# A graph layer on one core: row scaling and splitting dealt out anew among three engines, and count windows and row groups issued slot by slot

## What was changed

Scaling moves from ScalarE to VectorE (chunks 0, 1, 3, 5, 7) and GpSimd (chunks 2, 4, 6). The high halves move from VectorE to ScalarE, the low halves from VectorE to GpSimd. The chunks are cut differently: the first is seven blocks and not four, the last three. In the second block windows are issued one in every slot, `keep_counts` follows them, groups may stand in odd slots, and the smallest distance of two groups is three slots and not four.

```diff
@@ -29,8 +29,9 @@
 PAD_ID = 8191
 PARTS = 3
 HALVES = 2
-X_CHUNKS = ((0, 4), (4, 11), (11, 18), (18, 25), (25, 32), (32, 39), (39, 45), (45, 49))
+X_CHUNKS = ((0, 7), (7, 14), (14, 21), (21, 28), (28, 35), (35, 42), (42, 46), (46, 49))
 STAGE = 3
+Y_ON_POOL = (2, 4, 6)
 HT = 16
 HI_COLS = 50
 HI_RING = 6
@@ -128,8 +129,8 @@
         s_hist = sem("s_hist"); s_histall = sem("s_histall"); s_deg = sem("s_deg"); s_sqrt = sem("s_sqrt")
         s_iotab = sem("s_iotab"); s_iotap = sem("s_iotap"); s_lowp = sem("s_lowp")
         s_rs = sem("s_rs")
-        s_ya = sem("s_ya"); s_p0 = sem("s_p0"); s_r = sem("s_r"); s_p1 = sem("s_p1"); s_p2 = sem("s_p2")
-        s_high = sem("s_high")
+        s_yv = sem("s_yv"); s_yp = sem("s_yp"); s_p0 = sem("s_p0"); s_r = sem("s_r"); s_p1 = sem("s_p1"); s_p2 = sem("s_p2")
+        s_high = sem("s_high"); s_low = sem("s_low")
         s_differ = sem("s_differ"); s_bits = sem("s_bits"); s_pairs1 = sem("s_pairs1"); s_half = sem("s_half")
         s_step = sem("s_step"); s_steps = sem("s_steps"); s_stepsum = sem("s_stepsum")
         s_below = sem("s_below")
@@ -304,6 +305,17 @@
                             .to_broadcast([P, HT, P // 2, 2]),
                             lo2[:, g * HT:(g + 1) * HT, :].unsqueeze(2).to_broadcast([P, HT, P // 2, 2]), ALU.subtract
                         ).then_inc(s_lowp, 1)
+
+                    pool.wait_ge(s_rs, 1)
+                    for c in Y_ON_POOL:
+                        b0, b1 = X_CHUNKS[c]
+                        for b in range(b0, b1):
+                            last = nc.gpsimd.tensor_scalar(xs[:, b, :], xs[:, b, :], rs[:, b:b + 1], None, ALU.mult)
+                        last.then_inc(s_yp, 1)
+                    for c, (b0, b1) in enumerate(X_CHUNKS):
+                        pool.wait_ge(s_high, c + 1)
+                        nc.gpsimd.tensor_tensor(yp[:, b0:b1, D:HALVES * D], xs[:, b0:b1, :],
+                                                yp[:, b0:b1, 0:D].bitcast(F32), ALU.subtract).then_inc(s_low, 1)
 
                 @block.vector
                 def _(dve):
@@ -455,17 +467,11 @@
 
                     dve.wait_ge(s_rs, 1)
 
-                    def high_half(c):
+                    def scaled(c):
                         b0, b1 = X_CHUNKS[c]
-                        if c == 0:
-                            dve.wait_ge(s_indeg, 1)
-                        nc.vector.tensor_copy(yp[:, b0:b1, 0:D], xs[:, b0:b1, :]).then_inc(s_high, 1)
-
-                    def low_half(c):
-                        b0, b1 = X_CHUNKS[c]
-                        dve.wait_ge(s_high, c + 1)
-                        nc.vector.tensor_tensor(yp[:, b0:b1, D:HALVES * D], xs[:, b0:b1, :],
-                                                yp[:, b0:b1, 0:D].bitcast(F32), ALU.subtract)
+                        for b in range(b0, b1):
+                            last = nc.vector.tensor_scalar(xs[:, b, :], xs[:, b, :], rs[:, b:b + 1], None, ALU.mult)
+                        last.then_inc(s_yv, 1)
 
                     def remainder(c):
                         b0, b1 = X_CHUNKS[c]
@@ -497,12 +503,13 @@
                         nc.vector.tensor_scalar(general[0:1, :], in_ps[0:1, P:P + 1], reached[0:1, 0:1],
                                                 float(2 * E + GROUPS), ALU.add, ALU.not_equal).then_inc(s_flag, 1)
 
+                    scaled(0)
                     for c in range(CHUNKS):
+                        if c + 1 < CHUNKS and c + 1 not in Y_ON_POOL:
+                            scaled(c + 1)
                         remainder(c)
-                        high_half(c)
                         if c >= 1:
                             last_part(c - 1)
-                        low_half(c)
                         if c == 4:
                             in_degrees()
                     last_part(CHUNKS - 1)
@@ -556,17 +563,12 @@
                     act.wait_ge(s_deg, 1)
                     nc.scalar.activation(rtmp[:, :], deg[:, :], ACT.Sqrt).then_inc(s_sqrt, 1)
 
-                    def scaled(c):
-                        b0, b1 = X_CHUNKS[c]
-                        if c == 0:
-                            act.wait_ge(s_rs, 1)
-                        for b in range(b0, b1):
-                            last = nc.scalar.activation(xs[:, b, :], xs[:, b, :], ACT.Copy, scale=rs[:, b:b + 1])
-                        last.then_inc(s_ya, 1)
-
                     def first_part(c):
                         b0, b1 = X_CHUNKS[c]
-                        act.wait_ge(s_ya, c + 1)
+                        if c in Y_ON_POOL:
+                            act.wait_ge(s_yp, Y_ON_POOL.index(c) + 1)
+                        else:
+                            act.wait_ge(s_yv, sum(i not in Y_ON_POOL for i in range(c + 1)))
                         if c >= STAGE:
                             act.wait_ge(s_ystore[c % STAGE], c // STAGE * 16)
                         nc.scalar.copy(stage[:, c % STAGE, 0:b1 - b0, 0:D], xs[:, b0:b1, :]).then_inc(s_p0, 1)
@@ -577,13 +579,20 @@
                         nc.scalar.copy(stage[:, c % STAGE, 0:b1 - b0, D:2 * D], rest[:, c % 2, 0:b1 - b0, :]
                                        ).then_inc(s_p1, 1)
 
-                    scaled(0)
+                    def high_half(c):
+                        b0, b1 = X_CHUNKS[c]
+                        if c == 0:
+                            act.wait_ge(s_indeg, 1)
+                        nc.scalar.copy(yp[:, b0:b1, 0:D], xs[:, b0:b1, :]).then_inc(s_high, 1)
+
                     first_part(0)
                     for c in range(CHUNKS):
                         if c + 1 < CHUNKS:
-                            scaled(c + 1)
                             first_part(c + 1)
                         middle_part(c)
+                        if c >= 1:
+                            high_half(c - 1)
+                    high_half(CHUNKS - 1)
 
                 @block.tensor
                 def _(pe):
@@ -733,7 +742,6 @@
             ACC_AFTER = 3
             SUMS_AFTER = 4
             slots = [FIRST_SLOT + g * SLOTS_A_GROUP[0] // SLOTS_A_GROUP[1] for g in range(GROUPS)]
-            slots = [slot + slot % HOT_WINDOWS for slot in slots]
 
             def group_slot(g):
                 return slots[g]
@@ -755,11 +763,10 @@
                     if at <= slots[g] < at + SUMS_AFTER + 2:
                         slots[g] = at + SUMS_AFTER + 2
                     if g >= 1:
-                        slots[g] = max(slots[g], slots[g - 1] + 2 * HOT_WINDOWS)
+                        slots[g] = max(slots[g], slots[g - 1] + 3)
             assert all(b > a for a, b in zip(slots, slots[1:]))
             gathered_at = [gathered_from(b) for b in range(BG)]
             assert not any(at <= slot < at + SUMS_AFTER + 2 for at in gathered_at for slot in slots)
-            assert not any(slot % HOT_WINDOWS for slot in slots)
 
             group_at = {group_slot(g): g for g in range(GROUPS)}
             hot_at = {(group_slot(g - 1) + 1 if g else 0): g for g in range(GROUPS)}
@@ -888,10 +895,9 @@
                     for Q in range(PAIR_RING):
                         pair_up(Q)
                     for u in range(ALL):
-                        if u % HOT_WINDOWS == 0 and u < WINDOWS:
-                            for w in range(u, u + HOT_WINDOWS):
-                                keep_counts(w)
-                            if u // HOT_WINDOWS + PAIR_RING < BATCHES:
+                        if u < WINDOWS:
+                            keep_counts(u)
+                            if u % HOT_WINDOWS == 1 and u // HOT_WINDOWS + PAIR_RING < BATCHES:
                                 pair_up(u // HOT_WINDOWS + PAIR_RING)
                         for n in ends_due(u, 0):
                             if ends[n][1] != DENSE:
@@ -995,9 +1001,8 @@
                     for u in range(ALL):
                         if u in group_at:
                             group(group_at[u])
-                        if u % HOT_WINDOWS == 0 and u < WINDOWS:
-                            for w in range(u, u + HOT_WINDOWS):
-                                window(w)
+                        if u < WINDOWS:
+                            window(u)
                         if WB <= u < PRODUCTS:
                             product(u)
                         for n in ends_due(u, 1):
```

## What the kernel has to compute

```python
t1 = feat @ W1
msg = t1[src] + feat[src] * feat[dst] @ W2
scale = sqrt(out_deg[src]) * sqrt(out_deg[dst])
agg = segment_sum(msg / scale[:, None], dst, num_segments=n)
embed = where(in_cnt[:, None] > 0, t1 + agg, 0) + b
embed = leaky_relu(embed, 0.01)
embed = embed / maximum(norm(embed, axis=1, keepdims=True), 1e-12)
return layernorm(x + embed)
```

## The kernel as it stood

| What | Value |
|---|---|
| Time, median of three runs (lowest to highest) | 969.53 us (968.31 to 970.15) |
| The profiled execution: its time, its span | 968.31 us, 966.5 us |
| Busy share of the span: PE, DVE, ACT, POOL | 81%, 77%, 54%, 64% |
| Making y, 179.0 to 237.1 us, busy: DVE, ACT, POOL | 53.70, 43.04, 0.00 us |
| All engines enter the second block | 237.9 us |
| First gather issued (it waits for the last store) | 242.86 us |
| 500 to 700 us, busy: PE, DVE, ACT, POOL | 200.00, 153.11, 100.53, 148.20 us |
| PE waits on gathered rows from 262 to 945 us | 5.9 us |
| A 1344 KB store of `y_parts`, issue to landing | 5.1 us |

### One profiled run, no edit

One profiled execution on the slowest core, in us unless ns is written; L12 is line 12 of the kernel. 1 busy time (PEld: TensorE's weight loads), 2 busy tenths in 40 slices (PEclk: granted clock), 3 DMA queues, 4 the chain that ended last, 5 costly groups with the idle time before them and its releaser, 6 DMA issues.

```text
span 966.5 us, 24106 instructions
## 1 busy us (share of the span) xinstructions
PE 778.7 (81%) x9235; PEld 639.3 (66%) x9235; DVE 741.5 (77%) x1557; ACT 520.7 (54%) x1453; POOL 614.8 (64%) x590
## 2 busy tenths in 40 slices
PE   2416565000799999999999999999999999999992
PEld 2315555000577887878788787888888888888781
DVE  9698999799557777777686877878687777787752
ACT  5839999684445454454444544545444554454431
POOL 3765996000777777776777777777777777777600
PEclk9997755555789999999999999999999999999997
DMA  9500000046556656565566656656656656565500
GB/s 314 157 5 2 2 2 1 16 161 224 149 159 171 174 164 179 158 178 164 167 179 174 185 169 176 174 166 174 175 167 177 172 169 172 169 181 161 167 28 16
DMA packets 62426, 137.73 MB, mean 143 GB/s; under 512 B 10630, under 2 KB 36292, under 8 KB 62308
## 3 DMA queue, kind: packets, MB, share of 16 engines
q0 software_dynamic: 34480, 105.55, 38.9%
q1 hardware_dynamic: 27828, 30.60, 9.6%
HBM read 120.07 MB, written 16.03 MB: 141 GB/s over the span
## 4 chain that ended last, share of the span: by engine, by line
PE 67%; DVE 12%; ACT 9%; issue 4%; POOL 3%; DMA 3%; DVEq 0%; POOLq 0%; SPq 0%
PE g_ps L957 38%; PE emb_ps L991 9%; PE win_ps L944 9%; PE grp_ps L927 8%; ACT lo_step L536 4%; ACT lo_hotp L530 3%; POOL words L285 2%; PE uvT_ps L979 2%; DVE stage L481 1%; DVE rest L475 1%; DMA y_rows<-y_parts,idx_tab 1%; DVE yp L462 1%; POOL y_rows L812 1%; DVE hi_hot L359 1%; DVE starts_below L331 1%
## 5 line engine op out<-in xcount | busy, mean ns | idle before, releaser
L812 POOL DMA_INDIRECT y_rows<-y_parts,idx_tab x520 | 496.8, 955 | 178.1 <-issue 137.7
L957 PE MATMUL g_ps<-yp,counts 128*128 128x512 f32 x1617 | 443.6, 410 | 0.0
L845 ACT CAST counts<-win_ps 128x392 fp32r<-128x392 f32 x528 | 230.8, 489 | 305.8 <-PE win_ps L944 299.5
L957 PEld LDWEIGHTS g_ps<-yp,counts 128*128 128x128 f32 x1617 | 287.8, 191 | 48.1
L1057 DVE TENSOR_TENSOR key_hot<-iota_w,pairs 128x784 f16<-128x784 f16 x264 | 148.3, 562 | 154.0 <-PE win_ps L944 151.5
L1057 DVE TENSOR_TENSOR lo_hot<-iota_w,pairs 128x1024 f16<-128x1024 f16 x264 | 179.5, 680 | 0.0
L944 PE MATMUL win_ps<-key_hot,lo_hot 128*128 128x98 f16 x2112 | 143.2, 211 | 24.4 <-DVE lo_hot L1057 22.1
L944 PEld LDWEIGHTS win_ps<-key_hot,lo_hot 128*128 128x128 f16 x2112 | 111.1, 99 | 64.2 <-DVE lo_hot L1057 33.0
L301 POOL TENSOR_TENSOR lo_hotp<-iota_half,lo 128x2048 bf16<-128x2048 bf16 x24 | 89.2, 3746 | 23.1 <-PE step_ps L618 23.0
L991 PE MATMUL emb_ps<-w_sb,uvT 128*128 128x256 f32 x392 | 97.2, 391 | 4.2 <-ACT uvT L872 4.2
L927 PEld LDWEIGHTS grp_ps<-hot,y_rows 128*128 128x128 bf16 x3120 | 86.8, 96 | 18.3 <-issue 8.7
(11 more groups left out here) (141 smaller groups left out, 702.9 us busy)
## 6 DMA issues: line engine op xcount, KB each, us to landing
y_rows<-y_parts,idx_tab POOLq DMA_INDIRECT x520
y_parts<-stage SPq DMA_DIRECT2D x5, 1344.0 KB, 5.1
xs<-in_x_dram SPq DMA_DIRECT2D x1, 6144.0 KB
xb<-in_x_dram SPq DMA_DIRECT2D x48, 128.0 KB
out_dram<-emb SPq DMA_DIRECT2D x48, 128.0 KB, 3.0
y_parts<-stage SPq DMA_DIRECT2D x2, 768.0 KB, 4.3
y_parts<-stage SPq DMA_DIRECT2D x1, 1152.0 KB, 4.6
src_i<-in_src_t_dram SPq DMA_DIRECT2D x1, 784.0 KB, 4.7
```

The source lines that it names most:

```text
L812: nc.gpsimd.indirect_dma_start(out=y_rows[:, k % RING, t, :], out_offset=None, in_=y_dram[:, :], in_offset=bass.IndirectOffsetOnAxis(ap=id ...
L845: nc.scalar.copy(counts[:, c % 2, :, i * WN:(i + 1) * WN], win_ps[:, i % 2, 0:KEYS].rearrange("p (d s) -> p s d", s=BLOCKS)).then_inc(s_cn ...
L957: last = nc.tensor.matmul(g_ps[:, c % 2, :], counts[:, c % 2, s, :], yp[:, s, :], start=(s == 0), stop=(s == BLOCKS - 1))
```

## Expected

The prediction took VectorE to bound the making of y and TensorE the second block. From 969.5 us it took 13 us for the shorter y stage, 3 for gathers and 1 for slots: 952.5 us, range 944 to 963 us.

## Measured

Change in run time: +2.8%.

The changed kernel takes 996.45 us (median of four runs, 996.11 to 998.06) against 969.84 us: a ratio of 1.0279, 95% interval 1.0261 to 1.0297. The forecast was 952.5 us, within 944 to 963 us. Its profiled span is 995.5 us against 966.5 us.

The account below looks back on a forecast made before the run.

Parts of the forecast that it names:

- Two passes fewer on VectorE leave 28 us, and the scaling adds 13 us: While y is made: losing high and low halves leaves VectorE 28 us; scaling 31 blocks adds 13, about 41 us.
- GpSimd keeps up at 3.3 us per low half of seven blocks: While y is made: all 49 blocks take GpSimd 23 us, keeping up with the chunks; its last two pieces add some 3 us.
- a gain of 13 us: Start of the second block: all engines expected there at about 225 us, not 237.9.
- 3 us from earlier gathers: Early second block: the first gather no longer stands 5 us behind, so early groups wait less, counted as 3 us.
- Switches between windows and products show no cost: Second block, TensorE: six products after eight window matmuls take 0.245 us each, as in longer runs, so switching costs nothing.
- Evener slots save 1 us: Second block: evener group slots may save 1 us of the 5.9 us of waits on rows.
- The way to the other side: Both stages: half-speed GpSimd subtractions leave y's stage as long, doubled switches cost 13 us; about 980 us, slower given 0.06.

## Review

### Why the prediction was wrong

**The cause.** The kernel became 26.6 us slower (969.84 to 996.45 us) for two reasons. First, a window is four short matmuls of 98 columns, and windows issued one per slot instead of in pairs double the passages from these to the products of 512 columns; each passage leaves TensorE idle for a weight load. Splitting the window pairs on TensorE alone made the kernel 19.5 us slower. Second, while y is made, the subtractions for the low halves of y, now on GpSimd, and VectorE's subtractions exclude each other. Moving only the low halves made the kernel 12.0 us slower. The new slots for the groups of gathered rows gave 2.9 us back when changed alone. So the second block should lose 19.5 - 2.9 = 16.6 us, and with all of its changes and y made as before the kernel lost 16.5. With the 12.0 us the sum is 28.6 us; the remaining -2.0 us is what the moves of the scaling and of the high half and the new chunks add between them, or interplay. No run has these without the low halves.

**What bounds the kernel.** I said that VectorE sets the pace while y is made and TensorE after that. Both hold: VectorE was busy for 53.7 of 58.1 us, TensorE without a gap from 500 to 700 us. The work that the change moves while y is made was on the path.

**Two passes fewer on VectorE leave 28 us, and the scaling adds 13 us.** Counted as work this was near: with GpSimd at rest VectorE scaled a block in 0.27 us, so 31 blocks are 8 us and not 13. But in the changed kernel three such scalings beside GpSimd's low halves took 11.96 us, and one subtraction of 2.01 us took 5.80 us. VectorE was busy for 66.74 us, waits inside its instructions included, where I had forecast 41. ScalarE's work came as forecast, 34.58 us for 35.

**GpSimd keeps up at 3.3 us per low half of seven blocks.** This is the step that turned a gain of 13 us into a loss. The rate was off by little, 3.97 us against 3.3. What failed is the silent assumption that the two engines work side by side. With the low half alone moved, GpSimd's subtraction stretched from 3.8 to 5.67 us while VectorE finished its own, and VectorE's next stretched from 2.01 to 5.59 us. I took the rate from GpSimd's subtractions of the one-hot stage (mean 3746 ns), most of which ran beside VectorE comparisons that stretched neither: 28 comparisons inside them took 1.211 us, six apart from them 1.213. Those comparisons read one of their two inputs from PSUM, the subtractions of the y stage read both from SBUF.

The sign of the exclusion stood in that very group. Of its 24 subtractions 23 took 3.61 us, and one took 6.86. It is the one that was issued while VectorE ran an operation with both inputs in SBUF, in these lines of the timeline before (start, length in us):

```profile
54.81 5.08 DVE L399 TENSOR_TENSOR words<-words,thr 128x3200 f32<-128x3200 int32 x1
56.50 6.86 POOL L301 TENSOR_TENSOR lo_hotp<-iota_half,lo 128x2048 bf16<-128x2048 bf16 x1
```

VectorE's operation ended at 59.89 us, and GpSimd's at 63.36, 3.47 us later. Only the mean of the group was read, and it hides this.

The Trainium skill states this as a rule: by "SBUF — State Buffer", section "Who interferes with whom", VectorE and GpSimd share a port pair that is an exclusive lock, and a VectorE instruction with two SBUF inputs contends with a GpSimd one that reads SBUF. The 5.67 and 5.59 us of the strict turns agree with it.

**GpSimd's scaling of 18 blocks.** I left it out of the sum. With VectorE waiting it took 0.91 us a block, 16.2 us in all, over three times VectorE's price; beside VectorE it took 31.3 us, as a GpSimd scaling issued beside VectorE's subtractions lasted up to 4.29 us. Since the low halves stand behind it in GpSimd's program, they began at 210.4 us, 18 us after ScalarE had started the first high half.

**3 us from earlier gathers.** The wait was to go and did shrink: GpSimd's first gather was issued at 252.5 us, 2.5 us after the block began and not 4.9. It gained nothing. With y made as before and the whole new second block the first gather came 4.9 us after the block began, and from there to the end that kernel took 745.5 us, the same as the changed one.

**Switches between windows and products show no cost.** This is the other wrong step. I compared the mean product of a run of six behind a window (0.245 us) with that of a run of 18 (0.243 us, 927.73 to 932.11 us) and found no difference. Single records show that the run of 18 follows a 0.216 us matmul whose successor is recorded 0.19 us early, so that its length contained time of the group before. The true interval inside a run is 0.232 us, and the first product after a window takes 0.317 us. The way in costs 0.067 us and the way back 0.015 us; 244 more ways in and 234 more ways back are 19.9 us, and splitting the pairs alone cost 19.5 us. That this is idle time and no fixed cost of the switch was shown by streaming the last window matmul's 98 columns twice: 528 matmuls of double length, and 996.83 us against 996.45. The three products of before that directly follow a transpose of 0.109 us pay only 3 to 8 ns: from the transpose by way of the product to the next one it is 0.344 to 0.349 us, where 109 + 232 ns would be 0.341.

So a product's weights need 0.067 + 0.046, about 0.11 us, from the start of the matmul ahead. That the time goes into the weights is read from their records: the load behind a first product's starts 0.110 us after it. The Trainium skill, "TensorE: Matmul & The Clock Gate", section "LDWEIGHTS (loading the stationary operand)", gives the load as the columns divided by 1.2 in ns, an estimate of 107 ns for 128 columns; the products' fp32 weights agree with 0.11 us. The windows' f16 weights, of 128 columns too, followed each other at 0.046 us, so the estimate does not hold for them.

**Evener slots save 1 us.** The sign was right and the size 2.9 us when changed alone.

**The way to the other side.** As what could make the kernel slower I named a slow GpSimd beside a busy VectorE and a cost of doubled switches. I gave them 980 us together, and slower a chance of 0.06. The pair of switches costs 0.082 us and not 0.05, and the stage did not stay the same but grew by 12.1 us. Neither way to lose was ruled out by a row, and the 6.86 us subtraction spoke for one of them; together they were worth far more than 0.06.

### What to carry to other kernels

Work on an idle engine is free only if it shares nothing with the engine that it relieves: look in the trace for a place where both run the same kinds of operands at once, and compare the lengths there with those alone, instruction by instruction: one outlier in a group can be the sign, and a mean hides it. Small matmuls in a stream of large ones are best kept together, since each return to large weights shows a load that only a matmul of about 0.11 us or more ahead would hide; spreading work "evenly" over slots can cost more than the bunching did. Read switches from start-to-start intervals of single instructions, not from the mean of a merged run.

### What the runs showed of the hardware

- VectorE and GpSimd took strict turns on subtractions with all operands in SBUF. Even an addition of one element a partition lasted 3.23 us beside a GpSimd subtraction, and 0.16 us otherwise; a reduction with one input lasted 0.18 us beside the same subtraction.
- A one-input scaling waited too where the other engine subtracted: on VectorE 4.04 us beside a GpSimd low half, on GpSimd 4.29 us beside VectorE's subtractions.
- Two one-input scalings of 128x256 f32 slowed each other unevenly: VectorE's from 0.27 to 0.46 us a block (6.42/14), GpSimd's from 0.912 to about 0.947 us (its median in the changed kernel). Two of VectorE's fitted into each one of GpSimd's.
- A scaling of 128x256 f32 cost 0.27 us on VectorE, 0.41 on ScalarE (2.90/7) and 0.90 on GpSimd (16.22/18) (VectorE and GpSimd each with the other at rest).
- Doubling the columns of 528 matmuls from 98 to 196 changed the time by 0.4 us, inside the spread of the runs.
